# A message-passing layer: wide bias products, picks of the last group on ScalarE, columns read by quads, late picks ahead of the third layer's low parts

**Profiler page.** How to read it: one execution, slowest core, us unless ns; L and a number is a source line. 1 busy time by engine, 2 the same in 40 slices (tenths; PEclk the granted TensorE clock), 3 DMA queues, 4 the chain that set the end, 5 groups by cost and what they waited for, 6 DMA issues and landing times. The chain is left out here.

```text
span 2704.1 us, 54160 instructions
## 1 busy us (share of the span) xinstructions
PE 2226.7 (82%) x12062; PEld 1745.0 (65%) x12062; DVE 1899.5 (70%) x4557; ACT 1406.1 (52%) x2232; POOL 1676.1 (62%) x1608
## 2 busy tenths in 40 slices
PE   5587677777787888888888888889999999968766
PEld 4465555655565676667676666777777777746545
DVE  7275676877765777777777767777777777746588
ACT  5476455665666455655655555556666665510012
POOL 1447676777777776776766656667777777740000
PEclk9798888999988999999999999999999999989988
DMA  8837685434434666665555666666666666548734
GB/s 276 219 87 226 213 286 165 156 127 154 129 126 130 212 192 206 197 202 186 183 177 168 210 210 200 200 217 199 201 199 194 203 194 200 178 150 231 216 104 131
DMA packets 371577, 503.89 MB, mean 186 GB/s; under 512 B 69201, under 2 KB 295153, under 8 KB 371474
## 3 DMA queue, kind: packets, MB, share of 16 engines
q1 hardware_dynamic: 281474, 277.54, 35.3%
q0 software_dynamic: 76272, 211.67, 23.5%
q10 hardware_dynamic: 13728, 13.67, 1.6%
HBM read 313.34 MB, written 189.37 MB: 186 GB/s over the span
## 5 line engine op out<-in xcount | busy, mean ns | idle before, releaser
L662 POOL DMA_INDIRECT by_node<-work,target x784 | 834.5, 1064 | 376.8 <-issue 218.9
L648 POOL DMA_INDIRECT work<-hn_tab,dst_c x784 | 820.2, 1046 | 273.3 <-issue 227.5
L972 PE MATMUL z3a<-a_p,f_p 128*128 128x512 f32 x1176 | 403.2, 452 | 40.0 <-DVE a_p L1274 39.9
L1274 DVE TENSOR_TENSOR a_p<-stage,a_p 128x512 fp32r<-128x512 f32 x392 | 264.1, 690 | 201.5 <-ACT a_p L775 153.6
L953 PE MATMUL wa<-f_p,a_p 128*128 128x256 f32 x2352 | 388.7, 315 | 0.0
L792 ACT ACTIVATE stage<-z3a,fb_sb 128x512 f32<-128x512 f32 x196 | 134.8, 688 | 455.4 <-PE z3a L972 455.4
L953 PE MATMUL wb<-f_p,a_p 128*128 128x256 f32 x2352 | 354.3, 297 | 0.0
L953 PEld LDWEIGHTS wa<-f_p,a_p 128*128 128x128 f32 x2352 | 340.6, 210 | 11.9 <-issue 2.2
L972 PE MATMUL z3b<-a_p,f_p 128*128 128x512 f32 x1176 | 341.2, 399 | 0.0
L953 PEld LDWEIGHTS wb<-f_p,a_p 128*128 128x128 f32 x2352 | 310.6, 193 | 15.1
L972 PEld LDWEIGHTS z3a<-a_p,f_p 128*128 128x128 f32 x1176 | 225.3, 197 | 142.5 <-issue 65.8
(11 more groups left out here) (194 smaller groups left out, 3928.0 us busy)
## 6 DMA issues: line engine op xcount, KB each, us to landing
x_sb<-by_node SPq DMA_DIRECT2D x264, 528.0 KB
work<-dist SPq DMA_DIRECT2D x196, 128.0 KB
work<-env_d SPq DMA_DIRECT2D x196, 128.0 KB
by_node<-zeros SPq DMA_DIRECT2D x126, 132.0 KB, 3.0
by_node<-zeros SPq DMA_DIRECT2D x8, 1716.0 KB, 18.5
by_node<-zeros SPq DMA_DIRECT2D x4, 3300.0 KB, 28.2
by_node<-zeros SPq DMA_DIRECT2D x49, 264.0 KB
work<-hn_tab,dst_c POOLq DMA_INDIRECT x784
```

Source lines behind the costliest of these rows:

```text
L648: pool.indirect_dma_start(out=hn_g[q][j // 2][:, (j % 2) * HID:(j % 2 + 1) * HID], out_offset=None, in_=hn_tab, in_offset=bass.IndirectOff ...
L662: pool.indirect_dma_start(out=by_node, out_offset=bass.IndirectOffsetOnAxis(ap=target[q][:, j:j + 1], axis=0), in_=mrow[q][:, j, :], in_of ...
L972: i = nc.tensor.matmul(z3[m][:], f2_p[wi][:, kk, m * P:(m + 1) * P], a2_p[c1][ai][:, kk, :], start=kk + term == 0, stop=kk + term == 3)
L1274: V.tensor_tensor(a2_p[k % 2][1][:, m, :], a2[m], a2_p[k % 2][0][:, m, :].bitcast(F32), ALU.subtract).then_inc(done, 1)
```

**Old kernel.**

| what | us |
|---|---|
| time, median of 3 runs | 2694.7 (2691.38 to 2702.92) |
| the profiled execution's own time | 2705.84 |
| its span in the trace | 2704.1 |
| TensorE matmuls busy | 2226.7 (82%) |
| VectorE busy | 1899.5 (70%) |
| GpSimd busy | 1676.1 (62%) |
| ScalarE busy | 1406.1 (52%) |
| a pair of quad loads issued at 1601.76 | 7.84 until landed |
| the fourth addition of that step begins at | 1608.86 |
| the pick at that step's end begins at | 1611.24 |

**Reference program.**

```python
h = relu(layernorm(x))                                  # 6250 nodes x 256
env = 0.5 * (cos(d * pi / 10) + 1) * (d < 10)           # 100000 edges
r = exp(-0.5 * ((d[:, None] - centers) / (abs(widths) + 1e-5)) ** 2) * env[:, None]
r = silu(r @ rbf_w1 + rbf_b1) @ rbf_w2 + rbf_b2
W = silu(r @ filt_w1 + filt_b1)
W = silu(W @ filt_w2 + filt_b2) @ filt_w3 + filt_b3     # 100000 x 256
msg = (h[dst] @ node_w + node_b) * W
agg = segment_sum(msg, src, 6250)
f = layernorm(h + agg) * ln_g + ln_b
out = x + f * sigmoid(f @ gate_w + gate_b)
```

**Modification.** The last group's tiles are aligned to 128 rows instead of 256, so that it has 57 quads and not 69; each of its tiles then has an addition of its own. Its picks are made by ScalarE as relu(1 - (row - column)^2), with six load buffers instead of three. Two bias products of 256 columns become one of 512. The four columns of a quad are read together, without bounds checks. A step's last pick stands ahead of the fourth addition and of the third layer's low parts. The placement scans of groups 2 and 3 are spread in another way over the iterations. The first stage's node groups go in batches of 1, 1, 2, 2, 2, 2; small computations of weights move with them, and the clearing of the table is shared out differently.

```diff
-ALIGN = (P, P, P, 2 * P)
-QUADS = (69, 69, 57, 69)
+ALIGN = (P, P, P, P)
+QUADS = (69, 69, 57, 57)
...
 RING = 3
+DEEP = 2 * RING
 UNROLLED = 5
 AHEAD = 8
-N_POOL_ZERO = 21
+N_POOL_ZERO = 17
+SP_ZERO = 16
 HALF_WAY = FIRST[1]
 PAIRS = (NB + 1) // 2
-BULK = {1: (UNROLLED, 3), 2: (HALF_WAY, 2), 3: (FIRST[2], 3)}
+BULK = ((1, UNROLLED, 3, 0, 9), (2, HALF_WAY, 6, 0, 3), (2, PH_IT, 2, 18, 4), (3, PH_IT + 4, 2, 0, 13))
...
+        ph += [work[:, i * 4 * ROW:(i + 1) * 4 * ROW].rearrange("p (t c) -> p t c", t=4) for i in range(DEEP - RING)]
...
@@ -588,16 +600,22 @@
             two(N_SUPER // 2 - 1, True, more=False, dist_more=False)
 
             landed(N_SUPER)
+            for i in range(RING, DEEP):
+                load(Q_FIRST[3] + i - RING, i)
+            for i in range(RING):
+                sp.wait_ge(seg_ready, 4 * (Q_FIRST[3] - RING + i + 1))
+                load(Q_FIRST[3] + RING + i, i)
             sp.dma_start(gw_sb, gate_w.rearrange("(k p) n -> p k n", p=P)).then_inc(bc_in, 16)
             for dst, src in ((lg_bc, ln_g), (lb_bc, ln_b)):
                 sp.dma_start(dst, row(src)).then_inc(bc_in, 16)
+            with sp.Fori(0, QUADS[3] // DEEP - 1) as it:
+                for i in range(DEEP):
+                    sp.wait_ge(seg_ready, it * (4 * DEEP) + 4 * (Q_FIRST[3] + i + 1))
+                    load(it * DEEP + Q_FIRST[3] + DEEP + i, (i + RING) % DEEP)
+            for i in range(QUADS[3] % DEEP):
+                first = QUADS[3] // DEEP * DEEP + i
+                sp.wait_ge(seg_ready, 4 * (Q_FIRST[3] + first - DEEP + 1))
+                load(Q_FIRST[3] + first, (first + RING) % DEEP)
...
+            def last_pick_of(m, i, n, more=True):
+                act.wait_ge(row_ready, m + 1)
+                act.wait_ge(last_pick, m + AHEAD)
+                act.sem_inc(act_pass, 1)
+                for e in range(4):
+                    o = act.activation(off[:, e, :], iota_f[:], ACT.Square, bias=row_f[i % 2][:, e:e + 1], scale=-1.0)
+                o.then_inc(off_ready, 1)
+                if more:
+                    row_of(m + 1, (i + 1) % DEEP, n + (i + 1) // DEEP)
+                act.wait_ge(off_ready, m + 1)
+                act.wait_ge(seg_ready, 4 * m + 4 * (Q_FIRST[3] - RING + 1))
+                act.sem_inc(act_pass, 1)
+                act.activation(pick[i % RING], off, ACT.Relu, bias=1.0, scale=-1.0).then_inc(last_pick, 1)
...
-            def sums(tile, q, e, slot, bank, new_quad, behind, together=False):
-
-                if new_quad:
-                    pe.wait_ge(pick_ready, q + 1)
+            def sums(tile, e, slot, bank, behind):
+
-                half = 0 if together else e % 2
-                nc.tensor.matmul(bank[:, half * HID:(half + 1) * HID], pick[slot][:, e, :], ph[slot][:, e, 0:HID],
-                                 start=not together or e % 2 == 0, stop=not together or e % 2 == 1).then_inc(seg_ready, 1)
+                nc.tensor.matmul(bank[:, e % 2 * HID:(e % 2 + 1) * HID], pick[slot % RING][:, e, :], ph[slot][:, e, 0:HID],
+                                 start=True, stop=True).then_inc(seg_ready, 1)
...
+                    nc.tensor.matmul(wps[pair][:], ones_bf[:], bias_parts[:, 0:1, :].to_broadcast([96, 2, HID]), start=True, stop=False)
                     for i2 in range(2):
                         tile = pair * 2 + i2
                         o = wps[pair][:, i2 * HID:(i2 + 1) * HID]
-                        nc.tensor.matmul(o, ones_bf[:], bias_parts[:, 0, :], start=True, stop=False)
                         for kk in range(2):
                             for term, (ai, wi) in enumerate(TERMS):
                                 i = nc.tensor.matmul(o, a3_p[c2][ai][:, kk, tile * P:(tile + 1) * P], f3_p[wi][:, kk, :],
-                                                     start=False, stop=kk + term == 3)
+                                                     start=False, stop=i2 + kk + term == 4)
...
+            def last_sums(first, slot):
+                for e in range(4):
+                    tile = first * 4 + e
+                    sums(tile - e % 2, e, slot, last_bank[(4 * slot + e) // 2 % 6], 12)
+
+            for i in range(RING):
+                pe.wait_ge(pick_ready, Q_FIRST[3] - RING + i + 1)
+                last_sums(Q_FIRST[3] - RING + i, i)
+            with pe.Fori(0, QUADS[3] // DEEP) as it:
+                for i in range(DEEP):
+                    pe.wait_ge(last_pick, it * DEEP + i + 1 + AHEAD)
+                    last_sums(it * DEEP + Q_FIRST[3] + i, (i + RING) % DEEP)
+            for i in range(QUADS[3] // DEEP * DEEP, QUADS[3]):
+                pe.wait_ge(last_pick, i + 1 + AHEAD)
+                last_sums(Q_FIRST[3] + i, (i + RING) % DEEP)
...
-            COUNTED = (0, 14, 32, NB)
-
-            def two_groups(p):
-
-                for g in (2 * p, 2 * p + 1):
+            COUNTED = (0, 0, 14, 32, NB)
+
+            def batch(i, gs):
+
+                for g in gs:
                     ve.wait_ge(x_in[g], 16)
+                if i == 0:
+                    grid()
+                if 1 <= i < 4:
+                    for b in range(COUNTED[i], COUNTED[i + 1]):
                         count(0, b, b, b % 2)
-                if p == 1:
+                if i == 2:
                     phase()
-                if p == 3:
+                if i == 3:
+                    basis_numbers()
+                if i == 4:
                     envelope()
                     first_places(0, (0,))
-                if p == 4:
+                if i == 5:
                     small_weights()
...
-            def add(tile, bank, half, together=False):
-
-                at = ve.value_load(win_row[0:1, bass.ds(tile, 1)], min_val=0, max_val=NB * HID)
+            def columns_of(q):
+
+                return nc.values_load_multi_w_load_instructions(
+                    win_row[0:1, bass.ds(q * 4, 4)], engines=[mybir.EngineType.DVE], min_val=0, max_val=NB * HID, skip_runtime_bounds_check_because='the table holds no column beyond the spare one')[1]
+
+            node_cols = [None, None]
+
+            def add(tile, at, bank, half):
+
                 node = agg[:, bass.ds(at, HID)]
                 ve.wait_ge(seg_ready, tile - half + 2)
                 ve.wait_ge(add_ready, tile + AHEAD)
-                V.tensor_tensor(node, node, bank[:, half * HID:(half + 1) * HID], ALU.add).then_inc(add_ready, 1 + together)
+                V.tensor_tensor(node, node, bank[:, half * HID:(half + 1) * HID], ALU.add).then_inc(add_ready, 1)
...
-            PAIR_AT = {1: {0: (0, 1), 2: (2,)}, 2: {0: (0,), 2: (1,)}, 3: {0: (0,), 1: (1,), 2: (2,)}}
+            PAIR_AT = {2: {0: (0,), 2: (1,)}, 3: {0: (0, 1), 2: (2,)}, 6: {0: (0, 1), 1: (2,), 2: (3, 4), 3: (5,)}}
 
             def step(t, n, k, a):
+                def columns(i):
+                    if sums_on(t, a):
+                        node_cols[i % 2] = columns_of(quad(n, i))
+
                 def sum_of(j):
                     if sums_on(t, a):
-                        add(tile_of(n, k, j), sum_bank[(3 * k + j // 2) % 2], j % 2)
+                        i, e = (6 * k + j) // 4, (6 * k + j) % 4
+                        add(tile_of(n, k, j), node_cols[i % 2][e], sum_bank[(3 * k + j // 2) % 2], j % 2)
...
+                if k % 2 == 0:
+                    columns(3 * k // 2)
                 sum_of(0)
...
+                if k % 2 == 1:
+                    columns((3 * k + 1) // 2)
                 sum_of(2)
...
+                for j, (g, first, per, pair, rounds) in enumerate(BULK):
+                    if first <= a < first + rounds:
+                        for i in PAIR_AT[per].get(k, ()):
+                            i += (n - first) * per
+                            places_of(g, pair + i, i * 6 + (PAIRS_BEFORE[j] * 6 + 1))
                 if UNROLLED <= a < HALF_WAY and k in LATE_COUNTS:
                     for i in LATE_COUNTS[k]:
                         b = (n - UNROLLED) * 6 + i
                         count(3, b, b + 3 * NB, i % 2)
-                sum_of(3)
-                if exists(t - 1):
-                    rest3(t - 1, k + 1, 0)
-                sum_of(4)
-                if exists(t - 1):
-                    rest3(t - 1, k + 1, 1)
                 if k % 2 == 0:
                     pick_of(3 * k // 2 + 2)
                 elif exists(t + 1) or k == 1:
                     pick_of(3 * (k + 1) // 2)
+                sum_of(3)
+                if exists(t - 1):
+                    rest3(t - 1, k + 1, 0)
+                if k % 2 == 0:
+                    columns(3 * k // 2 + 1)
+                sum_of(4)
+                if exists(t - 1):
+                    rest3(t - 1, k + 1, 1)
                 sum_of(5)
 
...
+            def last_sums(first, slot):
+                cols = columns_of(first)
+                for e in range(4):
+                    add(first * 4 + e, cols[e], last_bank[(4 * slot + e) // 2 % 6], e % 2)
+
+            for i in range(RING):
```

(120 more changed lines are left out.)

**Effect.** Faster: a run takes 4.9% less time than it did.

The changed kernel takes 2565.28 us (median of 4 runs, 2562.9 to 2565.67) against 2696.93 us of the kernel before beside it (4 runs, 2691.38 to 2702.92): a ratio of 0.951 with a 95% interval of 0.9487 to 0.9532.

The account below looks back on a forecast made before the run. It took no single engine to be full in the edge loop, with GpSimd's eight transfers as each step's floor. From 2694.7 us it subtracted 45 (loop), 29 (quads) and 3 (first batches), giving 2618 us, between 2570 and 2670.

Parts of the forecast that it names:

- a floor of 10.7 us per step: Edge loop with sums: eight GpSimd transfers per step, each 1.06 us plus 0.28 us of issue, estimated at 10.7 us.
- half of 91 us: Edge loop: 65 steps falling from 12.3 to 10.9 us would give 91 us; half was credited, minus 45 us.
- the column reads and the spread scans shorten VectorE's chain: Edge loop: unchecked column reads and scans at two pairs per iteration instead of three shorten VectorE's chain; no separate size.
- the pick ahead of the low parts swaps one wait for another: Edge loop: the late pick moves 2.4 us forward, while the low parts come 0.69 us later; no separate gain.
- The feared delay of 1.4 us per step: Edge loop: moved picks await loads, delaying low parts in 128 steps, plus 179 us; about 2840 us at worst; slower: 0.07.
- wide bias products move the same columns: Edge loop, TensorE: wide bias products move as many columns as before, so nothing was added for them.
- twelve fewer quads of 2.4 us each give 29 us: After the loop: 60 quads instead of 72, the pace kept at 2.4 us per quad, minus 29 us.
- the shorter first batches give 3 us: First stage: shorter first batches of node groups save some 3 us.
- the sum: Whole kernel: the predicted savings added together, 77 us off 2694.7 us, giving 2618 us.

**Why the prediction was right in its direction and too small in its size.**

The prediction was 2618 us, between 2570 and 2670 us; the kernel took 2565.28 us. The main cause of the outcome is the bounds check on the column that each addition reads. With the checked read put back alone the changed kernel took 2641.2 us instead of 2565.28; with a read per addition but no check it took 2563.64 us; and the unchecked reads alone, put into the kernel before, made that 73.8 us faster (2630.22 against 2704.05 us). That is over half of the 132 us gained. Steps 68 to 152 lost 86 us when the check was put back.

The traces show two ways in which it costs, both on VectorE's sequencer. A check is a register operation of about 190 ns and an assertion of 23 ns, six per step, 6 x 0.213 = 1.28 us of sequencer time; additions that follow each other came 1.10 us apart instead of 0.93. In steps 72 to 84 that alone made 47.2 us of four steps, against 44.6 without checks: 0.65 us per step. And the loop is longer with checks, 307 instructions of VectorE and its sequencer in the trace per four steps against 223. In twelve rounds of it, steps 84 to 132, the sequencer stood still for 3.7 to 4.4 us behind the loop's branch while instructions were brought in; GpSimd was then idle for 6.5 to 10.4 us ahead of its next scatter, where in the changed kernel no such gap is over 2.9 us. From 1200 to 2100 us GpSimd's scatters waited 74.4 us for VectorE's targets with the checked read put back, against 10.8 us without it. Steps 84 to 132 lost 71 of the 86 us. An estimate from the 0.65 us per step gives 31 of the 71 us to the register work and 40 us to the pauses; no run takes away one without the other. Why the pauses come in these rounds and not in the three before, with as many instructions, stays open.

TensorE's clock does not explain it: from 1000 to 1400 us it was granted 1.00 of full speed before and after the change, and GpSimd's transfers there rose from 268 to 290. Where there are no scans (steps 152 to 195), the kernels with and without checks take 458.4 and 458.7 us: there GpSimd's transfers, 293 in 400 us, set the pace; at 1.06 us and 0.28 us to issue they fill 393 of the 400 us.

Of the Trainium skill's "Perfetto Trace Analysis", the section "Sequencer Loop" has a sequencer read instructions one by one, push those for the engine into a queue and execute control instructions itself. The trace agrees: the 190 and 23 ns stand on VectorE's sequencer, and additions followed each other by 1.10 instead of 0.93 us. Its section "Identifying the Most-Contended Engine" takes the busy share as the measure for VectorE; here that alone misled, for with the checks VectorE was busy 282 of 400 us and slower than without, at 306 of 400 us.

Point by point:

- That GpSimd's eight transfers of 1.06 us and 0.28 us of issue are a floor of 10.7 us per step: right. Steps 152 to 195 stayed at 10.7 us (458.7 / 43), and the stretch with scans came down to 932.9 / 84 = 11.1 us.
- That the loop would gain half of 91 us, the 91 being the difference between its slow and its fast steps: the step that failed most, a term given half its size without a row to say so. The stretch gave 86 us, nearly all of the bound. The half would have needed a new wait to take the rest back, and none came: the loop's picks waited 0.0 us for their loads from 1200 to 2100 us.
- That the column reads and the spread scans shorten VectorE's chain: the first did, though the pauses behind the branch were not in the prediction. With the scans put back alone the kernel took 2566.19 us, so without checks the spreading gave nothing that shows. With checks it is not settled: with these put back the stretch took 1019.1 us, as before the change, though it had 34 scan pairs in it and not 47, but it also had twelve pauses and the kernel before eight. That the two times agree is chance.
- That the pick ahead of the low parts swaps one wait for another: with the pick put back alone, the kernel took 2573.18 us; its ratio to the kernel before, 0.9515, is not to be told from the changed kernel's 0.951. Steps 152 to 195 took 469.0 us then, instead of 458.7. The feared delay of 1.4 us per step did not arise, and it rested on a misread row: the 7.84 us given as the landing of a pair of loads issued at 1601.76 us are two loads drawn together, the second issued at 1609.23 us. The pick that begins at 1611.24 us reads the quad whose load was issued at 1594.49 us and had landed by 1598.5 us, so it had 10 us to spare at its new place too.
- That wide bias products move the same columns and so give nothing: right; with narrow ones put back 2567.98 us, no difference that the runs resolve.
- That twelve fewer quads of 2.4 us each give 29 us: the stretch from the last third-layer result to the end shrank by 20.1 us, so the size was 9 us too large. About 5 us of it went to the wait for the last scattered rows: the first load of that group came 32.3 us after the last third-layer result (2261.5 to 2293.9 us) and 27.5 us before the change (2381.5 to 2409.0 us). The rest is the pace: from that load to the start of the last addition it was 176.1 us before and 150.9 us after, 25 us less. ScalarE could make a pick every 2.24 us, but a quad took 2.50 us, set by VectorE's four additions and the load of their columns.
- That the shorter first batches give 3 us: too small. The first step came 16.0 us sooner and steps 0 to 68 another 16.2 us. The kernel before with the unchecked reads alone kept the old figures there (138.8 and 761.0 us), so they belong to the rest of the change; which of the batches, the moved small computations and the shared clearing gave them was not tried.

By the traces the sum misses 41 us in the scan stretch, 29 us at the start and early steps, and has 9 us too much at the end.

**What to carry to other kernels.**

A runtime check on a loaded address is work of the engine's own sequencer, and it makes the loop longer: count it per instruction that it serves, and look at the sequencer's rows, at the gaps behind the loop's branch and at the queue for instructions before trusting the engine's busy share. Before a saving is halved for a wait that it might cause, look for the pace of a stretch that lacks the cost: here the later steps at 10.9 us already showed what the slower ones could reach. Of four parts that act on the same stretch one carried all that shows; undo each alone before giving it credit.

**What the runs showed of the hardware that was not expected.**

The load of a column into a register, 305 ns on VectorE's sequencer, cost nothing in the run of 2563.64 us though it came before every addition, while the check behind it cost 76 us. In these traces sequencer work costs nothing as long as it fits beside the instruction that the engine is running. Without the check an addition and a low part took 0.93 us together, and the sequencer's last operation ahead of an addition ended 0.42 us before it (1311.69 and 1312.11 us); with the check they took 1.10 us, and it ended only 0.05 us before (1313.59 and 1313.64 us). Behind the loop, where nothing long runs between one quad's additions and the next, the load of four columns stood on the path: 0.34 us of 2.43 us per quad.

A loop with checks can also pause at its branch: 307 instructions per round of four steps went with pauses of 3.7 to 4.4 us in twelve rounds, 35 pieces of instructions coming in from 1000 to 1400 us; with 259 (a read per addition without check) or 223 (a read per quad) there was no pause over 1 us in that stretch, and 3 or 2 pieces came in.
